# Attention outputs three steps behind the scores, and another order of the feed-forward matmuls

### Which function is being tuned?

```python
def local_attention(q, k, v):              # 16 heads of 64, windows of 32 tokens
    bk2, bv2 = (look(bk), look(bv))        # each window sees itself and the one before
    sim = jnp.einsum('bhwie,bhwje->bhwij', bq, bk2) * QK_SCALE
    sim = jnp.where(mask, -jnp.finfo(sim.dtype).max, sim)
    attn = jax.nn.softmax(sim, -1)
    out = jnp.einsum('bhwij,bhwje->bhwie', attn, bv2)
    return out.reshape(b, h, n, d)
...
def ffn_layer(x, g, bln, W1, b1, W2, b2):
    ...
    xn = (x - mu) / jnp.sqrt(var + 1e-05) * g + bln
    hg = xn @ W1 + b1
    a, gate = jnp.split(hg, 2, -1)
    return a * jax.nn.gelu(gate, approximate=False) @ W2 + b2
...
for i in range(DEPTH):                     # 6 layers
    x = attn_layer(shift_tokens(x), Wqkv[i], q_scale[i], k_scale[i], Wo[i]) + x
    x = ffn_layer(shift_tokens(x), ln_g[i], ln_b[i], W1[i], b1[i], W2[i], b2[i]) + x
```

### Which lines change?

The attention outputs of a chunk are computed three steps after its scores and no longer two, after the scores of the current chunk. The values are computed in the step of their chunk and no longer one step ahead. TensorE transposes q and k ahead of the probabilities in every step; ScalarE copies QKT first, then the outputs of chunk g-4, then PX. The shifted values are released by the semaphore of the XB copy itself. The feed-forward part runs in the third step of the next batch element's chunks and no longer in the second. In it, the first gate and up matmuls come ahead of the second half's transposes to token-major, and the third ones ahead of the second half's transposes back. The pipeline has one step more at its end.

```diff
-                return (k // B, k % B) if k >= 0 and g % SLOT == 1 else None
+                return (k // B, k % B) if k >= 0 and g % SLOT == 2 else None
...
-            WOUT, TOKS, FEAT, DOWN = (2, 5), (3, 5), (4, 2), (5, 0)
+            WOUT, TOKS, FEAT, DOWN = (2, 5), (3, 5), (4, 2), (5, 1)
...
                         if there(g + 1):
-                            sp.wait_ge(v_in.sem, v_in.take())
+                            sp.wait_ge(vp_in.sem, g + 2)
                             sp.dma_start(VS[WIN:P, c, :, :], VX[0:P - WIN, c, :, :]).then_inc(vs_dma.sem, 16)
...
                         project(0, range(PAIRS))
+                        if probs:
+                            pe.wait_ge(vp_in.sem, vp_in.peek(1))
                         project(1, range(3))
...
                             project_qk(g + 4)
+                        gate_and_up(0)
                         to_token_major(1)
-                        gate_and_up(0)
                         gate_and_up(1)
+                        gate_and_up(2)
                         to_feature_major(1)
-                        gate_and_up(2)
                         gate_and_up(3)
...
+                        if there(g - 1) or there(g - 3):
+                            pe.wait_ge(vp_in.sem, vp_in.take())
+                        if there(g - 3):
+                            pe.wait_ge(vs_in.sem, vs_in.take())
+                        if probs:
+                            pe.wait_ge(pn_in.sem, pn_in.take())
...
-                        if values or probs:
-                            pe.wait_ge(vp_in.sem, vp_in.take())
-                        if values:
-                            pe.sem_inc(v_in.sem, 1)
-                        if probs:
-                            c = (g - 2) % CH
...
                             mm.then_inc(sc_in.sem, 1)
+                        if there(g - 3):
+                            c = (g - 3) % CH
+                            if g - 3 > 0:
+                                pe.wait_ge(o_free.sem, o_free.take())
+                            for w in range(4):
+                                for t in range(2):
+                                    for h in range(2):
...
+                                            XB[keys, (g - 1) % CH, cols:cols + WIN],
...
                     def step(g):
-                        values, probs = there(g + 1), there(g - 2)
-                        if values or probs:
-                            cols = slice(0 if values else 256, 512 if probs else 256)
-                            act.wait_ge(vp_ps.sem, vp_ps.take())
-                            nc.scalar.activation(XB[:, (g + 1) % CH, cols], PX[:, cols], ACT.Copy)\
-                                .then_inc(vp_in.sem, 1)
+                        values, probs = there(g), there(g - 2)
                         if there(g):
                             c = g % CH
                             act.wait_ge(qkt_ps.sem, qkt_ps.take())
...
+                        if there(g - 4) and not feed_forward_at(g - 1):
+                            outputs(g - 4)
+                        if values or probs:
+                            cols = slice(0 if values else 256, 512 if probs else 256)
+                            act.wait_ge(vp_ps.sem, vp_ps.take())
+                            nc.scalar.activation(XB[:, g % CH, cols], PX[:, cols], ACT.Copy)\
+                                .then_inc(vp_in.sem, 1)
...
                         if feed_forward_at(g):
+                            outputs(g - 3)
                             feed_forward(*feed_forward_at(g), g)
 
-                    for g in range(-3, TOTAL + 3):
+                    for g in range(-3, TOTAL + 4):
```

More of the change, by code:

```diff
@@ L441, in mixed_layers_kernel @@
             vp_in = flow("values_and_transposed_probabilities_copied")
-            v_in = flow("values_of_chunk_ready")
             vs_dma = flow("shifted_values_dma")
@@ L578, in _ @@
                                 load_layer(done[0] + 1)
-                    for f in (wq_dma, v_in, vs_dma, qks_free, layer_dma, qks_dma):
+                    for f in (wq_dma, vs_dma, qks_free, layer_dma, qks_dma):
                         f.settle(sp)
@@ L587, in project_qk @@
                             pe.wait_ge(rot_in.sem, m - 1)
-                        if m > SLOT and m % SLOT == 6:
+                        if m > SLOT and m % SLOT == 7:
                             pe.wait_ge(xo_in.sem, xo_in.take(NH))
@@ L610, in feed_forward @@
                     def feed_forward(l, b, g):
+                        probs = there(g - 2)
                         def project(h, heads):
@@ L669, in step @@
                     def step(g):
-                        values, probs, ffn, tail = (there(g + 1), there(g - 2), feed_forward_at(g),
+                        values, probs, ffn, tail = (there(g), there(g - 2), feed_forward_at(g),
                                                      feed_forward_at(g - 1))
@@ L673, in step @@
                             project_qk(g + 3)
[L674 to L681, removed]
@@ L683, in values_and_probabilities @@
-                        def values_and_probabilities():
-                            if tail:
-                                pe.wait_ge(gelu_free.sem, gelu_free.peek(2))
-                            if probs:
[L687 to L693, removed]
-                            if values:
-                                l, b, pair, c = where(g + 1)
-                                for j in range(CB):
[L697 to L700, removed]
-                            if values or probs:
-                                last.then_inc(vp_ps.sem, 1)
@@ L704, in step @@
-                        if tail:
[L705 to L709, removed]
+                        if there(g):
+                            pe.wait_ge(qk_in.sem, qk_in.take())
+                            for k in range(2):
+                                for j in range(CB):
+                                    tr = nc.tensor.transpose(TQ[:, (2 * k + j) * P:(2 * k + j + 1) * P],
+                                                             QK[:, g % 2, j, k, :], ident[:, :])
+                            tr.then_inc(qkt_ps.sem, 1)
@@ new lines, in step @@
+                        if tail:
+                            pe.wait_ge(gelu_free.sem, gelu_free.peek(2))
+                        if there(g - 1) or there(g - 3):
[5 more added lines that the diff above has]
+                            for h in range(2):
+                                last = nc.tensor.transpose(
+                                    PX[:, 256 + h * P:256 + (h + 1) * P],
+                                    PB[:, g % 2, 2 * h:2 * h + 2, :].rearrange("p t k -> p (t k)"),
+                                    ident[:, :])
@@ new lines, in step @@
+                        if values:
+                            l, b, pair, c = where(g)
+                            for j in range(CB):
+                                t0 = (CB * c + j) * P
+                                last = nc.tensor.matmul(PX[:, j * P:(j + 1) * P], XSb[b][:, t0:t0 + P],
+                                                        WQ[:, pair * 384 + 256:(pair + 1) * 384],
+                                                        start=True, stop=True)
+                        if values or probs:
+                            last.then_inc(vp_ps.sem, 1)
@@ L754, in step @@
                             mm.then_inc(sc_in.sem, 1)
+                        if there(g - 3):
[4 more added lines that the diff above has]
+                                for t in range(2):
+                                    for h in range(2):
+                                        keys = slice(2 * WIN * t, 2 * WIN * t + 2 * WIN)
+                                        vals = VX if w % 2 else VS
+                                        cols = 256 + P * h + WIN * w
+                                        mm = nc.tensor.matmul(
+                                            PO[DH * h:DH * h + DH, t, WIN * w:WIN * w + WIN],
+                                            vals[keys, c, w // 2, DH * h:DH * h + DH],
+                                            XB[keys, (g - 1) % CH, cols:cols + WIN],
+                                            start=True, stop=True)
+                            mm.then_inc(o_ps.sem, 1)
                         if ffn:
@@ L810, in squares, with outputs @@
                                              PQ[:, m % 2, :], ACT.Square).then_inc(sq_in.sem, 1)
-                    def step(g):
-                        values, probs = there(g + 1), there(g - 2)
-                        if values or probs:
-                            cols = slice(0 if values else 256, 512 if probs else 256)
-                            act.wait_ge(vp_ps.sem, vp_ps.take())
-                            nc.scalar.activation(XB[:, (g + 1) % CH, cols], PX[:, cols], ACT.Copy)\
-                                .then_inc(vp_in.sem, 1)
+                    def outputs(m):
```

(9 more changed lines are left out.)

### What did one profiled run look like?

The page is one execution under the profiler, slowest core; times in us unless marked ns, Lnnn a source line. Parts: engine busy times, 40 slices in busy tenths (PEclk is TensorE's granted clock), DMA queues, the critical chain, the costliest instruction groups (busy, mean ns, idle before and its releaser), DMA issues. The chain is left out here.

```text
span 2392.9 us, 81109 instructions
## 1 busy us (share of the span) xinstructions
PE 2003.8 (84%) x33532; PEld 1489.2 (62%) x33532; DVE 1759.8 (74%) x3964; ACT 1492.5 (62%) x5173; POOL 1241.6 (52%) x869
## 2 busy tenths in 40 slices
PE   5549998999999999999998999989999964773377
PEld 2338767677676877758767577775877732432255
DVE  4568878688786887868778688786887837685754
ACT  2228768587685877858778587785877823451122
POOL 1138757477574776738767377673765701221000
PEclk8679999999999999999999999999999986885699
DMA  2011111021110211102111021110210100001000
GB/s 96 0 36 39 33 37 50 27 67 35 37 54 24 71 30 42 50 24 70 30 42 50 24 66 33 44 47 24 66 30 26 39 3 12 1 0 54 1 0 18
DMA packets 88157, 85.58 MB, mean 36 GB/s; under 512 B 15360, under 2 KB 82944, under 8 KB 87168
## 3 DMA queue, kind: packets, MB, share of 16 engines
q1 hardware_dynamic: 87808, 80.62, 11.9%
HBM read 25.51 MB, written 1.05 MB: 11 GB/s over the span
## 5 line engine op out<-in xcount | busy, mean ns | idle before, releaser
L1000 POOL TENSOR_TENSOR RN<-N,minus_half 128x8 f32<-128x8 f32 x384 | 632.7, 1648 | 179.8 <-DVE N L928 179.8
L840 ACT ACTIVATE PB<-PS,NMX 128x64 f32<-128x64 f32 x1536 | 462.0, 313 | 26.8 <-DVE NMX L948 10.0
L596 PE MATMUL PS<-WQ,XS 128*128 128x256 f32 x1536 | 434.5, 406 | 14.5 <-SPq L541 13.0
L995 POOL TENSOR_TENSOR RR<-R 128x512 f32<-128x512 f32 x192 | 244.6, 1274 | 151.6 <-DVE QK L958 151.6
L995 POOL TENSOR_TENSOR RR<-R1B,R2B 128x512 f32<-128x512 f32 x192 | 244.5, 1274 | 140.4 <-DVE QK L958 140.4
L840 ACT ACTIVATION_READ_ACCUMULATOR PB<-PS,NMX 128x1 f32 x1536 | 312.0, 203 | 0.0
L596 PEld LDWEIGHTS PS<-WQ,XS 128*128 128x128 f32 x1536 | 261.3, 190 | 69.8 <-SPq L541 13.3
L735 PE MATMUL PS<-XB,VS 64*64 64x32 f32 x6144 | 213.6, 223 | 91.4 <-ACT XB L817 91.4
L948 DVE TENSOR_REDUCE NMX<-PS 128x4 f32<-128x256 f32 x384 | 163.1, 425 | 172.2 <-PE PS L749 172.2
L735 PEld LDWEIGHTS PS<-XB,VS 64*64 64x64 f32 x6144 | 181.0, 134 | 147.1 <-issue 142.7
L958 DVE SCALAR_TENSOR_TENSOR QK<-RN,RR 128x512 f32<-128x512 f32 x384 | 261.9, 682 | 0.6 <-POOL RR L995 0.6
(11 more groups left out here) (212 smaller groups left out, 3715.0 us busy)
## 6 DMA issues: line engine op xcount, KB each, us to landing
VS<-XB SPq DMA_DIRECT2D x384, 96.0 KB, 2.1
VS<-XB SPq DMA_DIRECT2D x288, 32.0 KB, 2.6
WQ<-in_wqkv SPq DMA_DIRECT2D x40, 192.0 KB, 2.4
WO<-in_wo SPq DMA_DIRECT2D x6, 512.0 KB, 4.5
XS<-XT SPq DMA_DIRECT2D x10, 256.0 KB, 3.2
XS<-XT SPq DMA_DIRECT2D x10, 255.8 KB, 4.8
BIG<-in_wgu SPq DMA_DIRECT2D x1, 2048.0 KB, 8.3
W<-in_w SPq DMA_DIRECT2D x6, 341.0 KB, 4.2
```

The lines of the kernel that those rows point to most:

```text
L596: mm = nc.tensor.matmul(PQ[:, m % 2, j * 256:(j + 1) * 256], XSb[b][:, t0:t0 + P], WQ[:, pair * 384:pair * 384 + 256], start=True, stop=True)
L840: ex = nc.scalar.activation(PB[:, g % 2, u, :], SC[:, h, DH * t:DH * t + DH], ACT.Exp, bias=NMX[:, u:u + 1], accum_out=PSUMS[:, g % 2, u:u ...
L995: nc.gpsimd.tensor_tensor(RR[:, :, :], R1k[(g + 1) % 2][:, :, :], R2k[(g + 1) % 2][:, :, :], ALU.add)\
L1000: nc.gpsimd.tensor_tensor(RN[:, g % 2, :], N2[:, g % 2, :], minus_half[:, :], ALU.pow)
```

### What were the times without the change?

| | before |
|---|---|
| time, median of 3 runs | 2394.74 us (2388.17 to 2403.46) |
| the profiled execution, its time / its span | 2394.71 us / 2392.9 us |
| busy in the span: PE, DVE, ACT, POOL | 84%, 74%, 62%, 52% |
| PE in the stretch 160 to 2120 us (the pipeline) | 1754.44 of 1960 us, granted clock 0.97 |
| PE in the stretch 964 to 1035 us (attention alone) | 65.01 of 71 us, granted clock 1.00 |
| PE in the stretch 1035 to 1085 us (feed-forward part and some steps) | 48.14 of 50 us, granted clock 1.00 |
| PE's wait ahead of the transposed probabilities (L690) for SP | 20.4 us in 15 waits, the longest 2.3 us |

### What was expected?

A ring of dependences through XB, with no engine full, was taken to bound the steady step. A gain of 75 us less 20 us of losses gave 55 us, so 2338 us, with 2310 to 2374 us as the range.

### What happened to the run time?

The edit saved 2.7% of the run time.

The change made the kernel faster: median 2329.51 us (2328.24 to 2333.01, 4 runs) against 2393.40 us, a ratio of 0.973 with a 95% interval of 0.9696 to 0.9765. The profiled execution took 2333.01 us with a span of 2331.2 us, 61.7 us less than the span of 2392.9 us before.

A forecast was written before the change was run, and what follows sets the result against it.

The forecast's parts named there:

- a ring of dependences through XB: Steady attention step of 3.57 us: XB copy, outputs, scores, maxima, exponentials, next XB copy set its length; no engine is full.
- 75 us for the step: Steady attention step: wait for XB shrinks to 0 to 0.1 us, saving 50 to 90 us over 370 steps, say 75.
- 12 us lost to SP in the second batch elements of five layers: While loading weights, SP needs 13.77 us for four steps, falls behind and holds back the probabilities: about 12 us lost.
- 6 us lost in the feed-forward part: Third and fourth tiles' waits cost 0.5 us more than filling the YT wait saves: 6 us over twelve feed-forward parts.
- 2 us for the step at the end: End of the pipeline: the one extra step costs 2 us.
- The strongest way to the other side: SP stalls most second-batch-element steps, feed-forward part loses 3 us each time: about 2410 us; slower by over 1% given 0.03.

### Why was the prediction right, and which of its terms were not?

The main cause of the measured 63.9 us is that the steady attention step fell from 3.57 to 3.26 us, 358 times, 111 us in all, less 41 us that SP's queue gave back as stalls and 5 us of the feed-forward part. The step fell because the attention outputs, which waited for the XB copy of the same step ahead of the scores, now read one that is a step old and stand behind the scores. Both halves are needed: with the outputs three steps behind but ahead of the scores the step was 3.88 us and the kernel took 2491.57 us, and with the scores ahead but the outputs two steps behind it was 3.62 us and 2440.72 us. What the new order of ScalarE's copies and TensorE's transposes, kept in both, gives by itself was not run.

The prediction was 2338 us within 2310 to 2374 us; 2329.51 us lies within. Point by point:

- **That a ring of dependences through XB, and no full engine, set the step**: right. The rows of the kernel before, between two XB copies that start at 1000.38 and 1003.95 us:

```profile
1000.61 0.28 PE L717 MATMUL PS<-bandmask,identb 128*128 128x128 bf16 x2
...
1001.13 0.32 PE L735 MATMUL PS<-XB,VS 64*64 64x32 f32 x8 [0.24 <-ACT XB L817]
...
1001.73 0.45 PE L749 MATMUL PS<-QKT 64*32 64x64 f32 x32
...
1002.31 0.42 DVE L948 TENSOR_REDUCE NMX<-PS 128x4 f32<-128x256 f32 x1 [0.35 <-PE PS L749]
...
1002.77 0.32 ACT L840 ACTIVATE PB<-PS,NMX 128x64 f32<-128x64 f32 x1
```

  The copy ends at 1000.99 us; outputs (L735), scores (L749), maxima (L948) and exponentials (L840) follow each other, and the next copy starts when the last exponential is done. With XB out of the ring, TensorE was busy for 70.00 of 70 us in a clean stretch.
- **75 us for the step (a fall to 3.33 to 3.43 us)**: right in mechanism, too small. The step is 3.26 us, and the term is 111 us. The prediction took the recorded idle time of 0.25 us for the whole price of the wait. The starts tell another story: from the masks (L717) to the outputs it took 0.52 us before, 0.28 us of masks and 0.24 us idle, while after the change the next matmul starts 0.21 us behind the masks, in the tail of theirs. A wait also takes away the overlap of two matmuls. The kernel with the outputs two steps behind shows the same: 0.29 us of recorded wait, 0.36 us of step. The Trainium skill ("Perfetto Trace Analysis", Identifying the Most-Contended Engine) holds the busy time of matmuls for a poor measure of how close a kernel is to its limit, because they are pipelined. The traces agree: between 200 and 270 us TensorE was busy for 65.18 of 70 us before the change, 7% idle, and yet the step could lose 9%.
- **12 us lost to SP in the second batch elements of five layers**: right in place, too small. The stalls grew from 28.8 to 70.1 us, 41 us. In those second batch elements they grew from 24.3 to 51.0 us. Behind the load of a layer's weights, where the prediction put nothing, they grew from 4.1 to 20.8 us; short last steps take 2 us off the sum. The prediction set one SP round of 13.77 us against four steps of 3.35 us. That round was nearly the shortest: the 35 rounds of the kernel before that load a slice of weights and hold no feed-forward part took 13.38 to 19.51 us, with a median of 15.40 us (14.78 us after the change), and four steps came to 13.04 us. With the wait for the weight slice moved two steps later the kernel took 2283.56 us, and with the wait for the shifted values a step later too 2263.31 us; the same relief in the kernel before gave 2369.25 us. The distance between the relieved kernels, 105.9 us, is the change without SP. The Trainium skill ("DMA: Bandwidth & Descriptors", Rules for kernel authors) advises to issue a transfer early and to wait on its semaphore late; these runs agree, with 66.2 us in the changed kernel and about 20 us (2389.04 to 2369.25 us) in the one before.
- **6 us lost in the feed-forward part**: near the 5.2 us measured against the kernel before (39.60 against 39.13 us, eleven times), by the waits that were named, for the first gated tile (0.42 us) and the second half's normalisation (0.87 us). For the order of the matmuls itself the term was too small: beside the old order in the new pipeline it is 0.78 us each time, and the kernel with the old order took 2312.66 us. The stretch from 39.13 to 39.60 us also holds two attention steps, whose gain hid a part of it.
- **2 us for the step at the end**: the 2.8 us outside the measured stretches hold it together with the twelfth feed-forward part; it was not measured alone.

Two errors thus stood against each other: a gain 36 us too small and a loss to SP 29 us too small. That the total came so near is luck, as they nearly cancel. The strongest way to the other side was that SP would stall most steps of the second batch elements and the kernel would end at about 2410 us. Its first half was right in direction, but 44 of 150 such steps were longer than the steady one by over 0.1 us (16 before the change), and the 27 us by which their stalls grew did not eat the gain.

### What carries over to other kernels?

When a step is bound by a ring through several engines, write down which results it needs from its own iteration; taking one out of the ring helps only if the instruction that waited also stands behind the one that the ring still needs. Before a step is made shorter, compare it with the rounds of the queues that serve it, over many rounds and not one: a queue that waits for its own transfer right after issuing it becomes the next limit, and moving that wait to a later iteration costs no work. To fill a wait of one engine with later work, check that this work's inputs are not themselves later than the wait that it fills.

### What did the runs show of the hardware that was not expected?

- An idle time recorded ahead of a TensorE matmul understates what the wait costs: 0.24 us recorded ahead of the outputs cost 0.31 us of step, and 0.29 us cost 0.36 us in the kernel with the outputs two steps behind.
- A stall of TensorE can be followed by a step at the lower clock. Behind waits of 1.71, 1.77, 2.20 and 3.23 us the step with no idle time in it was 1.6 to 2.4 us longer than the steady one, with projections of 1.13 us taking up to 2.07 us. Other waits as long, such as one of 2.13 us, had no such step behind them.
- The exponentials, ScalarE reads of PSUM, became longer although their work is the same: mean 313 ns before and 332 ns after, their accumulator reads 203 and 222 ns. It goes with the place of the scores: with the outputs ahead of them the changed kernel has 312 and 203 ns again, and with the scores ahead and the outputs two steps behind they take 335 and 225 ns. In the changed kernel ScalarE still had idle time in each step (0.23 us) and TensorE had none. Why the reads become longer is open.
